# A recommendation tower on one core: eleven tables selected for every tile, pair copies of tiles 1 and 2 in two parts, and a new order of the last steps

**Profiler page.** One profiled execution on the slowest core, in us unless ns is written; L12 is line 12 of the kernel. 1 busy time (PEld: TensorE's weight loads), 2 busy tenths in 40 slices (PEclk: granted clock), 3 DMA queues, 4 the chain that ended last, 5 costly groups with the idle time before them and its releaser, 6 DMA issues.

```text
span 107.9 us, 2635 instructions
## 1 busy us (share of the span) xinstructions
PE 98.6 (91%) x1031; PEld 83.9 (78%) x1031; DVE 78.2 (72%) x168; ACT 70.2 (65%) x171; POOL 65.1 (60%) x69
## 2 busy tenths in 40 slices
PE   5799999998979979999999979899997999993992
PEld 1338888876768858888999969799995999982991
DVE  6999999997929994999988769804983231886111
ACT  4394699888696979475248769944984204898121
POOL 3777787777778777777777777777776600000000
PEclk9999999999999999999999999999999999999999
DMA  1689999999772865355422228122111110000000
GB/s 29 197 235 235 217 241 231 252 241 237 172 220 59 230 160 146 48 147 137 137 56 70 56 46 246 49 61 70 52 49 49 49 24 6 0 12 0 0 0 1
DMA packets 6087, 12.05 MB, mean 112 GB/s; under 512 B 2040, under 2 KB 3052, under 8 KB 6074
## 3 DMA queue, kind: packets, MB, share of 16 engines
q1 hardware_dynamic: 4068, 7.79, 28.5%
q0 software_dynamic: 1984, 4.07, 15.4%
q10 hardware_dynamic: 22, 0.02, 0.1%
HBM read 11.87 MB, written 0.00 MB: 110 GB/s over the span
## 4 chain that ended last, share of the span: by engine, by line
POOL 46%; PE 26%; issue 14%; DVE 8%; DMA 4%
POOL emb L386 46%; PE all_ps L489 10%; DVE pairs L628 6%; PE all_ps L476 5%; PE all_ps L517 4%; DMA emb<-in_tbl,idx 2%; PE all_ps L485 2%; PE all_ps L424 2%; DMA idx<-in_ids 2%; PE all_ps L588 2%; PE all_ps L524 1%; DVE embT L614 1%; PE all_ps L595 0%; DVE y L744 0%; DVE y L732 0%
## 5 line engine op out<-in xcount | busy, mean ns | idle before, releaser
L386 POOL DMA_INDIRECT emb<-in_tbl,idx x62 | 64.3, 1037 | 20.2 <-issue 18.6
L431 PE MATMUL all_ps<-pick,hi 125*128 125x512 f32 (+1 forms) x96 | 34.8, 371 | 0.1
L433 PE MATMUL all_ps<-pick,lo 125*128 125x512 f32 (+1 forms) x96 | 34.0, 364 | 0.0
L655 DVE TENSOR_SCALAR pick<-idb,rowid 125x1024 fp32r<-125x1024 f32 x40 | 28.6, 760 | 4.4 <-PE all_ps L433 4.4
L628 DVE COPY pairs<-all_ps 27x128 f32<-27x128 f32 (+10 forms) x86 | 23.0, 267 | 10.7 <-PE all_ps L476 8.0
L628 ACT COPY pairs<-all_ps 27x128 f32<-27x128 f32 (+9 forms) x90 | 22.2, 247 | 9.8 <-PE all_ps L476 7.7
L614 ACT COPY embT<-all_ps 128x512 f32<-128x512 f32 (+1 forms) x20 | 17.6, 936 | 7.1 <-PE all_ps L433 6.6
L431 PEld LDWEIGHTS all_ps<-pick,hi 125*128 125x128 f32 x96 | 18.1, 188 | 4.0 <-issue 0.8
L433 PEld LDWEIGHTS all_ps<-pick,lo 125*128 125x128 f32 x96 | 18.1, 189 | 2.8
L489 PE MATMUL all_ps<-pairs,w1p 128*128 128x128 f32 x128 | 16.4, 275 | 0.0
L489 PEld LDWEIGHTS all_ps<-pairs,w1p 128*128 128x128 f32 x128 | 15.3, 192 | 0.0
(11 more groups left out here) (41 smaller groups left out, 53.1 us busy)
## 6 DMA issues: line engine op xcount, KB each, us to landing
raw<-in_tbl SPq DMA_DIRECT2D x10, 448.0 KB
w1p<-in_w_pairs SPq DMA_DIRECT2D x4, 256.0 KB
emb<-in_tbl,idx POOLq DMA_INDIRECT x62, 3.5
raw<-in_tbl SPq DMA_DIRECT2D x10, 52.0 KB
w2s<-in_w SPq DMA_DIRECT2D x1, 512.0 KB
raw<-in_tbl SPq DMA_DIRECT2D x2, 224.0 KB
bot<-in_bottom SPq DMA_DIRECT2D x1, 256.0 KB, 9.4
w1b<-in_w_bottom SPq DMA_DIRECT2D x1, 256.0 KB
```

The source lines that it names most:

```text
L386: pool.indirect_dma_start(emb[:, t % 2, slot - FIRST_GATHERED, :], None, tables[f], bass.IndirectOffsetOnAxis(ap=idx[:, t, f:f + 1], axis= ...
L431: nc.tensor.matmul(acc, hi[:, k % SPLITS, chunk, :], pick[:, c, half, first:end], start=(c + half == 0), stop=False)
L433: last = nc.tensor.matmul(acc, lo[:, k % SPLITS, chunk, :], pick[:, c, half, first:end], start=False, stop=(chunk == CHUNKS - 1))
L655: nc.vector.tensor_scalar(pick[:, c], idb[:, k % IDBS], rowid[:, c:c + 1], None, ALU.is_equal).then_inc(s_pick, 1)
```

**Starting point.**

| what | value |
|---|---|
| time, median of 3 (range) | 109.31 us (108.23 to 109.44) |
| profiled execution: time, span | 109.74 us, 107.9 us |
| TensorE busy | 98.6 us, 91% of the span |
| VectorE, ScalarE, GpSimd busy | 78.2, 70.2, 65.1 us |
| TensorE clock granted, all 40 slices | 9 (90% or more of full speed) |
| TensorE waits between 7.8 and 51.6 us | 1.0 us for gathers, 0.7 us put down to a copy of ScalarE |
| waits for gathers over the whole span | 2.2 us in 4 waits |

**Reference program.**

```python
e = jnp.stack([tbl_f[ids[:, f]] for f in range(26)], axis=1)   # tables of 1000 to 125000 rows
all_emb = jnp.concatenate([r_bottom_output[:, None, :], e], axis=1)   # 512 x 27 x 128
gram = jnp.einsum('bfd,bgd->bfg', all_emb, all_emb)
z = gram[:, TRIU_I, TRIU_J]                                     # 351 pairs
h = jnp.concatenate([z, r_bottom_output], axis=1)
h = jnp.maximum(h @ W_top1 + b_top1, 0.0)                       # 479 -> 512
h = jnp.maximum(h @ W_top2 + b_top2, 0.0)                       # 512 -> 256
y = h @ W_top3                                                  # 256 -> 1
```

**Modification.**

- The tenth table is selected for all tiles at once; the eleventh for tiles 0 and 1 in its own step and for tiles 2 and 3 in `late`. No selected table is gathered any more (60 gathers for 62), so each tile has 15 gathered tables.
- `move_heads`, which copies the first 8 pieces of each engine for the first half of the products as soon as half of the Gram stage is done, now also runs for tiles 1 and 2.
- The selectors are made in two parts, two of four clears of `pairs` and the pad of tile 1 stand at the first Gram step, the pads of tiles 2 and 3 at the second, the pad of tile 0 is on ScalarE.
- ScalarE copies 8 pieces of tile 0 ahead of the late selection's copy (14 before).
- The last quad (tables 24 to 26 of `embT`) is turned into two banks and copied by VectorE and ScalarE.
- `ORDER`: the third quad of tile 1 goes ahead of table nine; `c0` ahead of `q31`; `g3` ahead of `a22`; three fill matmuls ahead of `zh`; one more ReLU of tile 2 inside the last tile's copies (`EARLY`, `RELU_AFTER`).

```diff
-FULL = 10
+FULL = 11
-EARLY = 3
+EARLY = 2
+FILLS = 3
 ORDER = """
-    o0 o1 q00 o2 q01 o3 q02 o4 r0 q03 o5 q10 o6 q11 o7 o8 o9
-    q12 q13 g0 m00 l0 m01 g1 m10 q20 q21 m11 q22 a00 a01 a02 q23 a03 g2 m2 b0 q30 a10 a11 a12 a13 q31 c0 b1 q32
-    a20 c1 a21 q33 a22 g3 m3 a23 zt b2 zh z1 z2 c2
+    o0 o1 q00 o2 q01 o3 q02 o4 r0 q03 o5 q10 o6 q11 o7 o8 q12 o9 o10
+    q13 g0 m00 l0 m01 g1 m10 q20 q21 m11 q22 a00 a01 a02 q23 a03 g2 m2 b0 q30 a10 a11 a12 a13 c0 q31 b1 q32
+    a20 a21 q33 c1 g3 m3 a22 a23 zt b2 f3 zh z1 z2 c2
 """
-RELU_AFTER = 6
+RELU_AFTER = 10
 HEAD = 8
-CUTS = {0: (20, 14), 1: (10, 10)}
+HEADED = (1, 2, 3)
+CUTS = {0: (20, 8), 1: (10, 10)}
...
-                    if t == LAST and m == PRODUCTS // 2 - 1:
+                    if t in HEADED and m == PRODUCTS // 2 - 1:
                         last.then_inc(s_half, 1)
...
+        def move_last_slots(copy):
+
+            slots = quad_slots(*LAST_QUAD)
+            copy(embT[:, LAST * P:B, slots[SPLIT_QUAD]:slots[-1] + 1],
+                 all_ps[:, SECOND_BANK, SPLIT_QUAD:len(slots), :].rearrange("p s b -> p b s")).then_inc(s_lastquad, 1)
...
-        def move_heads(eng, copy, engine, done):
-
-            heads = BY_ENGINE[LAST][engine][:HEAD]
-            eng.wait_ge(s_half, 1)
+        def move_heads(eng, copy, engine, t, done):
+
+            heads = BY_ENGINE[t][engine][:HEAD]
+            eng.wait_ge(s_half, HEADED.index(t) + 1)
...
-            def late_one_hot():
-
-                k = FULL
+            def late_one_hot(k):
+
                 dve.wait_ge(s_less, k + 1)
-                dve.wait_ge(s_turn, turn("onehot", 0, FULL - 1) + 1)
+                first = LATE_TILES * P
+                if k == FULL:
+                    dve.wait_ge(s_turn, turn("onehot", 0, FULL - 1) + 1)
+                    first = 0
...
-            for c in range(PAIR_CHUNKS):
-                nc.vector.memset(pairs[:, c, :], 0.0).then_inc(s_clear, 1)
+            selectors(AHEAD + 1, ONEHOT)
+            clear(0, PAIR_CHUNKS // 2)
...
                 if step == "gram" and t == 0:
-                    for later in range(1, TILES):
+                    pad(1)
+                    clear(PAIR_CHUNKS // 2, PAIR_CHUNKS)
+                    dve.wait_ge(s_clear, PAIR_CHUNKS)
+                if step == "gram" and t == 1:
+                    for later in range(2, TILES):
                         pad(later)
-                    dve.wait_ge(s_clear, PAIR_CHUNKS)
                 if step == "move":
-                    if t == LAST:
-                        move_heads(dve, nc.vector.tensor_copy, DVE, s_headD)
+                    if t in HEADED and i == 0:
+                        move_heads(dve, nc.vector.tensor_copy, DVE, t, s_headD)
```

More of the change, by code:

```diff
@@ L128, in plan @@
     names = {"o": "onehot", "r": "bottom", "q": "quad", "g": "gram", "m": "move", "l": "late",
-             "a": "layer1", "b": "layer2", "c": "layer3"}
+             "f": "fill", "a": "layer1", "b": "layer2", "c": "layer3"}
     ends = {"zt": "last_turned_bottom", "zh": "last_h1_bottom", "z1": "last_layer1", "z2": "last_layer2"}
@@ L146 @@
 TURN_BANKS = (4, 5, 6, 7, 0, 1)
-QUAD_BANKS = {(1, 2): 1, (1, 3): 2,
+QUAD_BANKS = {(1, 3): 2,
               (2, 0): 4, (2, 1): 5, (2, 2): 6, (2, 3): 4, (3, 0): 5, (3, 1): 4, (3, 2): 5, (3, 3): 4}
@@ L150 @@
 FIRST_PRODUCTS, PRODUCTS_BANK = 4, 0
+LAST_QUAD, SPLIT_QUAD, SECOND_BANK = (LAST, QUADS - 1), 2, 5
 BANK = [QUAD_BANKS.get((t, i), TURN_BANKS[n % len(TURN_BANKS)]) if step == "quad" else TURN_BANKS[n % len(TURN_BANKS)]
@@ L287, in build @@
         s_late = sem("s_late")
+        s_lastquad = sem("s_lastquad")
+        s_pad0 = sem("s_pad0")
         s_rest = sem("s_rest")
@@ L422, in turn_quad @@
                 pe.wait_ge(s_gather[t][q], 16 * len(slots))
+                if (t, q) == LAST_QUAD:
+                    wait_emptied(pe, n - 1)
                 for k, slot in enumerate(slots):
-                    last = nc.tensor.transpose(all_ps[:, BANK[n], k, :], emb[:, t % 2, slot - FIRST_GATHERED, :], ident[:])
+                    bank = SECOND_BANK if (t, q) == LAST_QUAD and k >= SPLIT_QUAD else BANK[n]
+                    last = nc.tensor.transpose(all_ps[:, bank, k, :], emb[:, t % 2, slot - FIRST_GATHERED, :], ident[:])
                 last.then_inc(s_turn, 1)
@@ L456, in late @@
                             pe.wait_ge(s_lo, split_steps(k, c))
-                            pe.wait_ge(s_pick, k * CHUNKS // 2 + c + 1)
+                        pe.wait_ge(s_pick, (k + 1) * CHUNKS // 2 + c + 1)
                         first = LATE_TILES * P if k == FULL - 1 else 0
@@ L463, in gram @@
                 wait_turns(pe, last_turn(t) if t else turn("onehot", 0, FULL - 1))
-                pe.wait_ge(s_pad, t + 1)
+                if t:
+                    pe.wait_ge(s_pad, t)
+                else:
+                    pe.wait_ge(s_pad0, 1)
+                if t == LAST:
+                    pe.wait_ge(s_lastquad, 1)
                 if t >= LATE_TILES:
@@ L538, in spread_ids @@
                     pe.wait_ge(s_less, k - 1)
+                if k > AHEAD:
+                    pe.wait_ge(s_sel, 2)
                 nc.tensor.matmul(idb_ps[k % 2], sel[:, k, :], idval[:], start=True, stop=True).then_inc(s_idmm, 1)
@@ L566, in _ @@
                     layer2(t)
+                if step == "fill":
+                    fill(all_ps[:, H1_TAIL_BANK], FILLS)
                 if step == "layer3":
@@ L603, in move_turned @@
                 slots = quad_slots(t, i)
+                if (t, i) == LAST_QUAD:
+                    slots = slots[:SPLIT_QUAD]
                 src = src[:, 0:len(slots), :].rearrange("p s b -> p b s")
@@ L629, in move_pair @@
                  src.rearrange("p k m g -> p g k m")[:, :, banks]).then_inc(done, 1)
-        def move_heads(eng, copy, engine, done):
-            heads = BY_ENGINE[LAST][engine][:HEAD]
-            eng.wait_ge(s_half, 1)
+        def move_heads(eng, copy, engine, t, done):
+            heads = BY_ENGINE[t][engine][:HEAD]
+            eng.wait_ge(s_half, HEADED.index(t) + 1)
             for s, n in heads:
                 if (s, PLACED[n][3]) in heads:
-                    eng.wait_ge(done, heads.index((s, PLACED[n][3])) + 1)
-                move_pair(copy, LAST, n, s, done, slice(0, BANKS // 2))
+                    eng.wait_ge(done, HEADED.index(t) * HEAD + heads.index((s, PLACED[n][3])) + 1)
+                move_pair(copy, t, n, s, done, slice(0, BANKS // 2))
         def y_place(t):
@@ L648, in one_hot @@
                 dve.wait_ge(s_less, k + 1)
+                left, right = columns(k)
                 for c in range(first, end):
@@ L654, in one_hot @@
                             dve.wait_ge(s_turn, turn("onehot", 0, k - 1) + 1)
-                    nc.vector.tensor_scalar(pick[:, c], idb[:, k % IDBS], rowid[:, c:c + 1], None,
+                    nc.vector.tensor_scalar(pick[:, c, :, left:right], idb[:, k % IDBS, :, left:right], rowid[:, c:c + 1], None,
                                             ALU.is_equal).then_inc(s_pick, 1)
@@ L661, in low_parts, with clear @@
                                         split_chunks(hi[:, k % SPLITS], k, step), ALU.subtract).then_inc(s_lo, 1)
-            def late_one_hot():
-                k = FULL
+            def late_one_hot(k):
                 dve.wait_ge(s_less, k + 1)
-                dve.wait_ge(s_turn, turn("onehot", 0, FULL - 1) + 1)
+                first = LATE_TILES * P
+                if k == FULL:
+                    dve.wait_ge(s_turn, turn("onehot", 0, FULL - 1) + 1)
+                    first = 0
                 for c in range(CHUNKS // 2):
-                    nc.vector.tensor_scalar(pick[:, c, :, 0:LATE_TILES * P], idb[:, k % IDBS, :, LATE_TILES * P:B], rowid[:, c:c + 1],
-                                            None, ALU.is_equal).then_inc(s_pick, 1)
+                    nc.vector.tensor_scalar(pick[:, c, :, first:first + B - LATE_TILES * P], idb[:, k % IDBS, :, LATE_TILES * P:B],
+                                            rowid[:, c:c + 1], None, ALU.is_equal).then_inc(s_pick, 1)
+            def clear(first, end):
+                for c in range(first, end):
+                    nc.vector.memset(pairs[:, c, :], 0.0).then_inc(s_clear, 1)
             def pad(t):
@@ L677, in _, with selectors @@
             dve.wait_ge(s_ident, 1)
-            nc.vector.tensor_copy(sel[:], ident[:, 0:ONEHOT].unsqueeze(2).to_broadcast([P, ONEHOT, TP])).then_inc(s_sel, 1)
+            def selectors(first, end):
+                nc.vector.tensor_copy(sel[:, first:end, :],
+                                      ident[:, first:end].unsqueeze(2).to_broadcast([P, end - first, TP])).then_inc(s_sel, 1)
+            selectors(0, AHEAD + 1)
             dve.wait_ge(s_idrow, 16)
@@ L701, in _ @@
                     one_hot(i + 1, 1, CHUNKS // 2)
[L702 to L707, removed]
+                elif step == "onehot":
+                    late_one_hot(FULL - 1)
```

(29 more changed lines are left out.)

**Outcome.** The edit cost 4.1% of the run time.

The changed kernel took 113.71 us (median; 112.91 to 114.84), the kernel before 109.21 us beside it. The ratio is 1.041, with a 95% interval of 1.029 to 1.053: slower. Run again, the changed kernel took 112.45 us and the kernel before 109.63 us beside it, a ratio of 1.035 (1.019 to 1.050).

The account below looks back on a forecast made before the run. TensorE, almost never idle, was taken to bound the kernel up to the first Gram stage, the copying engines from its end. Sum: +3.1 - 1.3 + 0.1 = +1.9 us on 109.31; predicted 111.0 us, range 109.2 to 112.2.

Parts of the forecast that it names:

- +2.2: Start of the first Gram stage: about 2.2 us later, from added selections and the copy cover lost, less what is given back.
- +0.9: From the first Gram stage's end to tile 2's Gram stage: 16.3 us against 15.4 before, so 0.9 more.
- TensorE's added selections cost 3.6 us: Before the first Gram stage: half of table nine and half of table ten are added, so TensorE's stretch grows by 3.6 us.
- two gather waits, 1.3 us, come back: Before the first Gram stage: two of TensorE's waits for gathers vanish, giving back 1.3 us.
- From there VectorE sets the pace: From the first Gram stage's end the copying engines set the pace; VectorE needs 6.18 us for tile 0's twenty pieces.
- pads and eight split pieces lengthen it: Between tiles 0 and 1 on VectorE: two pad clears, 0.65 us each; eight split pieces add 1.45 us, none hidden for tile 1.
- Splitting tile 2's copies gains nothing: Tile 2's copies in two parts: no gain, since TensorE has other work then.
- The tail gives back 1.3 us: Tail: a layer-one part fills the 1.80 us wait and a third layer starts ahead of a copy, together 1.3 us less.
- pays 0.1 for a ReLU: Tail: the additional ReLU costs 0.1 us.

**Why the prediction was wrong.**

The forecast was slower, 111.0 us, with a range up to 112.2; the time was 113.71 us, and 112.45 us when the kernel was run again. The direction and the main mechanism held; one term of the sum failed, and the time came out above the range.

**Main cause of the loss.** VectorE, which sets the start of the third tile's Gram stage (the products of all pairs, on TensorE), was given 2.9 us more to do between the first Gram stage and the third. With the copies of tiles 1 and 2 whole and the pad clears of tiles 2 and 3 (zeros for the unused slots of `embT`) back at the first Gram step, and all selections kept, that way fell from 20.16 to 17.25 us, the span from 111.2 to 108.3 us and the time to 110.61 us, a ratio of 1.018 to before, where the changed kernel has 1.041 and, repeated, 1.035. The added half tables cost less. They put the first Gram stage 3.3 us later (54.78 for 51.48 us), and half of that comes back by itself, because tile 1's Gram stage waits for half as many late selections: it starts 2.0 us after the end of the first one, for 4.0 us before. With the selections alone the span was 109.8 us, 1.9 over before.

The growth of the span divides into +3.3 (first Gram stage) - 1.8 (what the selections return) + 2.9 (clears and split copies) - 1.15 (third to last Gram stage) + 0.1 (from there to the end) = +3.35 us, measured +3.3. The forecast had +2.2, +0.9 for the second and third of these together, -1.3 and +0.1. The largest difference is in the first. The median time grew by 1.2 us more than the profiled execution, and that part stays open.

These are TensorE's waits in the stretch ahead of the first Gram stage: in the kernel before, in the changed kernel, and in the changed kernel run again.

```profile
24.92 0.63 PE L424 MATMUL all_ps<-ident,emb 128*128 128x128 f32 x4 [0.36 <-DMA emb<-in_tbl,idx]
...
30.37 0.63 PE L424 MATMUL all_ps<-ident,emb 128*128 128x128 f32 x4 [0.69 <-ACT embT L614]
...
39.86 0.63 PE L424 MATMUL all_ps<-ident,emb 128*128 128x128 f32 x4 [0.61 <-DMA emb<-in_tbl,idx]
```

```profile
21.26 0.66 PE L432 MATMUL all_ps<-ident,emb 128*128 128x128 f32 x4 [1.36 <-DMA emb<-in_tbl,idx]
...
26.35 0.63 PE L432 MATMUL all_ps<-ident,emb 128*128 128x128 f32 x4 [0.34 <-DMA emb<-in_tbl,idx]
```

```profile
19.82 0.66 PE L432 MATMUL all_ps<-ident,emb 128*128 128x128 f32 x4 [0.26 <-DMA emb<-in_tbl,idx]
...
24.89 0.63 PE L432 MATMUL all_ps<-ident,emb 128*128 128x128 f32 x4 [0.31 <-DMA emb<-in_tbl,idx]
...
38.94 0.63 PE L432 MATMUL all_ps<-ident,emb 128*128 128x128 f32 x4 [0.78 <-DMA emb<-in_tbl,idx]
```

- *TensorE's added selections cost 3.6 us, and two gather waits, 1.3 us, come back.* The first half held: a step of 0.23 us for 512 columns, 0.12 for 256, and alone the added selections put the first Gram stage 3.7 us later. **The second half is the step that failed.** TensorE waited 1.7 us for gathers and copies in that stretch before and 1.7 us after (1.4 us in the repeat), so nothing came back (0.3 us in the repeat). The forecast's 1.3 us are the waits of 0.69 us (which the profile puts down to a copy of ScalarE, not to a gather) and 0.61 us, at the fourth quad of tile 0 and the second of tile 1, a quad being up to four gathered tables turned at a time. In the first profile both are gone, but a new one of 1.36 us stands at the second quad of tile 0; in the repeat this is 0.26 us, and 0.78 us stand at the second quad of tile 1 again. So the first Gram stage moved by 3.3 us (2.6 in the repeat) and not by 2.2. What made the gathers late is shown in part: copying eight tables' selectors in one fast copy of 0.66 us stretched GpSimd's first gather from 1.1 to 1.7 us, and with two slower copies in its place it was 1.16 us. How much of TensorE's wait that explains isn't settled, since the wait at the second quad was 1.36 and 0.26 us in two executions of the same kernel, and 0.77 us with the slower copies.
- *From there VectorE sets the pace; pads and eight split pieces lengthen it.* Right, in place and nearly in size. Forecast were 1.3 us for the pads and 1.45 for the split copies of tile 1; undoing the pads took 1.45 us off the way from the first to the third Gram stage, undoing the split copies another 1.46. The way from the first stage's end to the third was forecast to grow by 0.9 us and grew by 1.1.
- *Splitting tile 2's copies gains nothing.* Right: 17.77 us from the third to the last Gram stage with and without it.
- *The tail gives back 1.3 us and pays 0.1 for a ReLU.* Nearly right: 1.15 us less from the third to the last Gram stage, and 0.1 more from there to the end (18.5 for 18.4 us).
- *The range.* It stopped 1.2 us above the forecast. That is no more than the spread of the first three times of the kernel before (108.23 to 109.44 us), so it left little for a term of the sum that missed by 1.3 us. Of the two times of the changed kernel one lies 1.5 us above the range and the other 0.25 us.

**What to carry to other kernels.**

Starting copies at half of their input pays only if the copying engine is idle then: the last tile's copies had waited for their Gram stage, tile 1's still stood behind tile 0's, and splitting them only added eight instructions per engine. It also has to be work that another engine waits for: tile 2's copies had waited too, by 2.05 us, and splitting them gained nothing, as TensorE had other work then. When work is moved on an engine, look for the gap it leaves and the one it enters; the two pad clears were free while VectorE waited for the first Gram stage and cost their full length one step later. And don't enter a wait for a transfer as a gain because that transfer goes: here two waits of 1.3 us together went in the first profile, and another of 1.36 us came ahead of them.

**What the runs showed of the hardware that was not expected.**

A copy of VectorE can hold up GpSimd's gathers. The selectors of 8 tables (1000 columns) were cast in 0.66 us, 1.5 columns per ns; those of 11 (1375 columns, 1.53 us) and the pair of 3 and 5 (1000 columns, 1.24 us) ran at 0.8 to 0.9. In the five executions with the fast copy beside it the first gather took 1.71 to 1.75 us, in the three without 1.10 to 1.16 us. The difference, about 0.6 us, is about the length of the fast copy.

Not every fast instruction of VectorE does this. In the changed kernel three compares in a row, 1024 columns in 0.7 us each, stand beside a whole gather that took 1.02 us:

```profile
8.60 2.12 DVE L681 TENSOR_SCALAR pick<-idb,rowid 125x1024 fp32r<-125x1024 f32 x3
```

```profile
9.18 1.02 POOL L391 DMA_INDIRECT emb<-in_tbl,idx  x1 [0.30 <-issue]
```

What sets these apart from the copy of the selectors no run here tests.

The Trainium skill, "SBUF — State Buffer", section "SBUF: two separate sides", says that a VectorE copy in the mode with two ports locks GpSimd out of the ports through which it writes the descriptors of its transfers; at the first gather this trace agrees, by the 0.6 us, while the gather at 9.18 us shows no such hold.

The Trainium skill, "VectorE: DVE Perf Modes", section "Mode 2×_2P — use both read ports for one tensor", has that mode need an even outermost dimension in SBUF, or an odd one that is equal on both sides. The fast copy had 8 there, the slow ones 11, 3 and 5. The trace agrees for the even 8; for the odd counts, equal on both sides as the kernel writes them, it agrees only if the source, each value of which is repeated 125 times, doesn't count as equal to its destination, which no run here shows.
